# Gate weights spread over the rows by DMA from a stored table instead of by matmuls and ScalarE copies

### What does this kernel compute?

```python
logits = jnp.einsum('bsd,de->bse', xn, Wr) + br
top_vals, top_idx = jax.lax.top_k(logits, K)                       # K = 2
w = jax.nn.softmax(top_vals, axis=-1)
w_full = jnp.einsum('bsk,bske->bse', w, jax.nn.one_hot(top_idx, E, dtype=w.dtype))
y = jnp.zeros(x.shape[:-1] + (DOUT,), x.dtype)
for e in range(E):
    h = jax.nn.gelu(jnp.einsum('bsd,dh->bsh', xn, W1[e]) + b1[e], approximate=False)
    y_e = jnp.einsum('bsh,hd->bsd', h, W2[e]) + b2[e]
    y = y + y_e * w_full[..., e, None]
```

### What was edited?

The gate weights stay f32. They are turned on TensorE by f32 transposes into a table of 16 (L3: 32) rows, which VectorE copies out of three PSUM banks in three steps; each step allows one piece of the table to be stored to DRAM. From there one DMA for each expert and piece reads each of two rows 64 times into one of six SBUF buffers of 128 partitions. The three bf16 parts, the `spread` matmuls, ScalarE's copies, the selector (1,024 columns of the weights) and GpSimd's cutting of b2 are gone. The bias matmul is one f32 matmul instead of three bf16 ones. The expert outputs have three PSUM banks instead of two.

```diff
--- before.py
+++ after.py
@@ -564,7 +564,7 @@
 GT = 128
 TILE_AT = [*range(0, COLS - GT, GT), COLS - GT]
 GTILES = len(TILE_AT)
-T_BANK = 1024
+WEIGHTS_IN = 6
 TURN_AT = {"L0": 8, "L1": 8, "L2": 8, "L3": 12}
 GATE_AT = {"L0": 3, "L1": 4, "L2": 3, "L3": 5}
 GELU_AND_TANH = "gelu_and_others"
...
         c.add(f"rank{e}", e)
...
 
         f = FFN[L]
         E, per, shared = f["E"], f["blocks"], f["shared"]
@@ -1220,29 +1219,27 @@
             ps = lambda name, *shape: ctx.enter_context(nc.psum_tensor(tag + name, [128, *shape], F32))
             sb = lambda name, shape, dt=F32: ctx.enter_context(nc.sbuf_tensor(tag + name, shape, dt))
             hid = [ps(f"hid{k}", 2, PIECE) for k in range(2)]
-            out_e = [ps(f"out{k}", PIECE) for k in range(2)]
-            shared_bank = ps("weight_plain", 2, PIECE)
-            weight, plain = shared_bank[:, 0, :], shared_bank[:, 1, :]
-            LG = shared_bank[:, :, :].rearrange("p a n -> p (a n)")
-            TB = shared_bank.bitcast(BF16)
+            outs = ps("out", 3, PIECE)
+            out_e = [outs[:, k, :] for k in range(3)]
+            plain = ps("plain", PIECE)
+            LG = plain
+            turned_rows = outs
             g = [sb(f"g{k}", [128, 2, WIDEST]) for k in range(ring)]
             product = [sb(f"product{k}", [128, WIDEST]) for k in range(2)]
-            weight_in = [sb(f"weight_in{k}", [128, WIDEST]) for k in range(3)]
+            weight_in = [sb(f"weight_in{k}", [128, WIDEST]) for k in range(WEIGHTS_IN)]
...
-            parts = sb("parts", [GT, GTILES, 3, 32], BF16)
-            identb = sb("identb", [128, 128], BF16)
-            b2_rest, b2_parts = sb("b2_rest", [96, 128]), sb("b2_parts", [96, 3, 128], BF16)
-            logits, step, compared, cleared, b2_step, parts_cut, turned, copied = (
-                sem(n) for n in ("logits", "step", "compared", "cleared", "b2_step", "parts_cut", "turned", "copied"))
-            hidden_ready, activated, multiplied, plain_ready, plain_taken, spread_ready, weight_copied, weighed, summed = (
-                sem(n) for n in ("hidden_ready", "activated", "multiplied", "plain_ready", "plain_taken", "spread_ready",
-                                 "weight_copied", "weighed", "summed"))
+            logits, step, compared, gate_ready, turned, copied = (
+                sem(n) for n in ("logits", "step", "compared", "gate_ready", "turned", "copied"))
+            rows_stored = [sem(f"rows_stored{k}") for k in range(len(WIDE))]
+            weight_loaded = [sem(f"weight_loaded{k}") for k in range(WEIGHTS_IN)]
+            hidden_ready, activated, multiplied, plain_ready, plain_taken, weighed, summed = (
+                sem(n) for n in ("hidden_ready", "activated", "multiplied", "plain_ready", "plain_taken", "weighed", "summed"))
             wide = lambda t: t[:, :].unsqueeze(2).to_broadcast([GT, R, E])
             rank = self.w(f"rank{E}").unsqueeze(1).to_broadcast([GT, R, E])
             bias = (both[:, :] if L == "L1" else self.w(L + "br")[:, 0:E]).unsqueeze(1).to_broadcast([GT, R, E])
-            CLEARED = 2 if E == 8 else 1
+            banks_of = lambda c: -(-WIDE[c][1] // PIECE)
             cols = lambda c: slice(*WIDE[c])
             rows = lambda h: slice(64 * h, 64 * h + 64)
             count = [0]
@@ -1250,20 +1247,23 @@
             with nc.Block() as block:
                 self.phases.clear_before(block)
 
-                @block.gpsimd
-                def _(pool):
-                    if E == 8:
-                        pool.memset(parts[:, :, :, :], 0.0).then_inc(cleared, 1)
-                    pool.tensor_copy(identb[:, :], self.w("ident")).then_inc(cleared, 1)
-                    pool.wait_ge(*self.ffn_loaded[L])
-                    b2 = self.w(L + "b2")[0:96, :]
-                    pool.tensor_copy(b2_parts[:, 0, :], b2).then_inc(b2_step, 1)
-                    pool.wait_ge(b2_step, 1)
-                    pool.tensor_tensor(b2_rest[:, :], b2, b2_parts[:, 0, :], ALU.subtract).then_inc(b2_step, 1)
-                    pool.wait_ge(b2_step, 2)
-                    pool.tensor_copy(b2_parts[:, 1, :], b2_rest[:, :]).then_inc(b2_step, 1)
-                    pool.wait_ge(b2_step, 3)
-                    pool.tensor_tensor(b2_parts[:, 2, :], b2_rest[:, :], b2_parts[:, 1, :], ALU.subtract).then_inc(b2_step, 1)
+                @block.sync
+                def _(sp):
+                    def load(s):
+                        c, e = s // E, s % E
+                        if s >= WEIGHTS_IN:
+                            sp.wait_ge(weighed, s - WEIGHTS_IN + 1)
+                        rows_of = gate_rows[0:2 * E, cols(c)].rearrange("(h e) n -> h e n", h=2)[:, e, :]
+                        sp.dma_start(weight_in[s % WEIGHTS_IN][:, 0:width[c]],
+                                     rows_of.unsqueeze(1).to_broadcast([2, 64, width[c]])).then_inc(weight_loaded[s % WEIGHTS_IN], 16)
+
+                    for c in range(len(WIDE)):
+                        sp.wait_ge(copied, banks_of(c))
+                        sp.dma_start(gate_rows[0:2 * E, cols(c)], gates[0:2 * E, cols(c)]).then_inc(rows_stored[c], 16)
+                    for s in range(len(WIDE) * E):
+                        if s % E == 0:
+                            sp.wait_ge(rows_stored[s // E], 16)
+                        load(s)
 
                 @block.tensor
                 def _(pe):
@@ -1276,13 +1276,6 @@
                                            xn[rows(h), cols(c)], start=True, stop=True)
                         mm.then_inc(hidden_ready, 1)
 
-                    def spread(s):
-                        if s:
-                            pe.wait_ge(weight_copied, s)
-                        c, e = s // E, s % E
-                        pe.matmul(weight[:, 0:width[c]], self.selector[:, 128 * e:128 * e + 128], parts_T[:, cols(c)],
-                                  start=True, stop=True).then_inc(spread_ready, 1)
-
                     def down(u):
                         c, e, n = units[u]
                         pe.wait_ge(activated, u + 1)
@@ -1292,22 +1285,19 @@
                             target, start, stop = plain, u % NB == 0, False
                         else:
                             s, k = turn[u] // per, turn[u] % per
-                            if k == 0 and s >= 2:
-                                pe.wait_ge(weighed, s - 1)
-                            target, start, stop = out_e[s % 2], k == 0, k == per - 1
+                            if k == 0 and s >= 3:
+                                pe.wait_ge(weighed, s - 2)
+                            target, start, stop = out_e[s % 3], k == 0, k == per - 1
                         for h in range(2):
                             mm = pe.matmul(target[rows(h), 0:width[c]], self.w(L + "w2", n * 64, 64), g[u % ring][:, h, 0:width[c]],
                                            start=start, stop=stop)
                         mm.then_inc(multiplied, 1)
 
                     def add_biases(c):
-                        if c == 0:
-                            pe.wait_ge(b2_step, 4)
-                        elif not shared:
+                        if c and not shared:
                             pe.wait_ge(plain_taken, c)
-                        for s in range(3):
-                            mm = pe.matmul(plain[:, 0:width[c]], b2_parts[:, s, :], parts_T[:, cols(c)], start=s == 0 and not shared, stop=s == 2)
-                        mm.then_inc(plain_ready, 1)
+                        pe.matmul(plain[:, 0:width[c]], self.w(L + "b2")[0:2 * E, :], gates[0:2 * E, cols(c)],
+                                  start=not shared, stop=True).then_inc(plain_ready, 1)
 
                     for t in range(GTILES):
                         mm = pe.matmul(LG[:, 2 * E * t:2 * E * t + 2 * E], xn[:, TILE_AT[t]:TILE_AT[t] + GT], self.w(L + "wr"),
@@ -1316,25 +1306,21 @@
                     pe.wait_ge(*self.ffn_loaded[L])
                     for u in range(turn_at):
                         up(u)
-                    pe.wait_ge(parts_cut, 4)
-                    pe.wait_ge(cleared, CLEARED)
+                    pe.wait_ge(gate_ready, 1)
                     for t in range(GTILES):
-                        k, at = TILE_AT[t] // T_BANK, TILE_AT[t] % T_BANK
-                        mm = pe.transpose(TB[0:96, k, at:at + GT], parts[:, t, :, :].rearrange("p s r -> p (s r)"),
-                                          identb[:, :])
-                    mm.then_inc(turned, 1)
+                        k, at = TILE_AT[t] // PIECE, TILE_AT[t] % PIECE
+                        mm = pe.transpose(turned_rows[0:2 * E, k, at:at + GT], w[:, 2 * t:2 * t + 2, :].rearrange("p h e -> p (h e)"),
+                                          self.w("ident"))
+                        if TILE_AT[t] + GT >= min(PIECE * (k + 1), COLS):
+                            mm.then_inc(turned, 1)
                     for u in range(turn_at, ring + 1):
                         up(u)
```

(67 more changed lines are left out.)

### What does the profiler show before the change?

One profiled execution on the slowest core, in us unless ns is written; L12 is line 12 of the kernel. 1 busy time (PEld: TensorE's weight loads), 2 busy tenths in 40 slices (PEclk: granted clock), 3 DMA queues, 4 the chain that ended last, 5 costly groups with the idle time before them and its releaser, 6 DMA issues. The chain is left out here.

```text
span 3005.1 us, 36772 instructions
## 1 busy us (share of the span) xinstructions
PE 2406.2 (80%) x11704; PEld 820.5 (27%) x11704; DVE 2497.0 (83%) x3182; ACT 1439.6 (48%) x2428; POOL 1973.8 (66%) x1485
## 2 busy tenths in 40 slices
PE   5878788787878787877777788777888887789898
PEld 1222222221212121212121222212552535542432
DVE  4999999999999999999999998898765556842545
ACT  4444444444445454545444444433655544655565
POOL 6999999999999999999998988977110000100000
PEclk7999999999999999999999987789879897879999
DMA  4223131323131323232222222311000005200000
GB/s 136 77 77 93 57 98 54 96 57 98 60 90 62 88 62 93 62 107 77 87 78 75 76 57 78 93 52 70 32 0 1 1 27 145 66 4 0 1 0 11
DMA packets 90056, 187.40 MB, mean 62 GB/s; under 512 B 13024, under 2 KB 42592, under 8 KB 89248
## 3 DMA queue, kind: packets, MB, share of 16 engines
q1 hardware_dynamic: 89888, 185.35, 21.2%
HBM read 152.88 MB, written 32.42 MB: 62 GB/s over the span
## 5 line engine op out<-in xcount | busy, mean ns | idle before, releaser
L531 POOL TENSOR_TENSOR ssm_weighed<-ssm_state,ssm_c_rep 128x750 f32<-128x750 f32 (+2 forms) x960 | 1356.8, 1425 | 146.4 <-DVE ssm_state L473 122.7
L426 ACT ACTIVATE work<-work,a_neg 128x750 f32<-128x750 f32 (+2 forms) x960 | 784.0, 818 | 1012.1 <-PE work L269 1004.3
L269 PE MATMUL work<-ssm_stack,selector 96*128 96x512 bf16 (+3 forms) x2986 | 778.9, 344 | 445.5 <-DVE ssm_state L473 413.4
L473 DVE TENSOR_TENSOR_SCAN ssm_state<-work,ssm_dbx 128x750 f32<-128x750 f32 (+2 forms) x1022 | 1012.6, 1046 | 4.2 <-ACT work L426 3.9
L319 PE MATMUL ysum<-ssm_weighed,ssm_weights 128*64 128x375 f32 (+1 forms) x3584 | 844.4, 552 | 0.0
L455 DVE TENSOR_TENSOR ssm_dbx<-work,ssm_b_rep 128x750 f32<-128x750 f32 (+2 forms) x640 | 551.2, 861 | 79.7 <-PE work L269 78.4
L269 PEld LDWEIGHTS work<-ssm_stack,selector 96*128 96x128 bf16 x2986 | 186.8, 99 | 1298.8 <-DVE ssm_state L473 836.5
L473 DVE TENSOR_TENSOR_SCAN ssm_state<-work,ssm_pool_dbx 128x187 f32<-128x187 f32 (+2 forms) x514 | 522.2, 1047 | 6.5 <-ACT work L426 5.4
L521 POOL TENSOR_TENSOR ssm_pool_dbx<-ssm_rows_in,ssm_b_rep 128x750 f32<-128x750 f32 (+2 forms) x320 | 456.2, 1426 | 12.8 <-DMA ssm_rows_in<-dx_rows 12.8
L319 PEld LDWEIGHTS ysum<-ssm_weighed,ssm_weights 128*64 128x64 f32 x3584 | 188.7, 143 | 302.6 <-issue 282.6
L825 POOL MEMSET atL3v<- 128x128 f32 x4 | 0.6, 205 | 137.6 <-POOLq L687 137.6
(11 more groups left out here) (433 smaller groups left out, 2443.7 us busy)
## 6 DMA issues: line engine op xcount, KB each, us to landing
ssm_rows_in<-dx_rows SPq DMA_DIRECT2D x512, 187.5 KB, 3.3
split<-ssm_part SPq DMA_DIRECT2D x60, 281.2 KB, 4.1
ssm_stack<-split SPq DMA_DIRECT2D x30, 562.5 KB, 7.1
ssm_rows_in<-dx_rows SPq DMA_DIRECT2D x44, 187.0 KB, 3.2
ssm_rows_in<-dx_rows SPq DMA_DIRECT2D x84, 93.5 KB, 2.7
skewL<-atL2pad SPq DMA_DIRECT2D x16, 282.0 KB, 3.5
dx_rows<-ssm_val SPq DMA_DIRECT2D x12, 375.0 KB, 3.8
atL2sh<-skewL SPq DMA_DIRECT2D x16, 280.5 KB, 3.0
```

Source lines behind the costliest of these rows:

```text
L269: mm = pe.matmul(work[:, start + a:start + b], selector[:, 128 * (k % 16):128 * (k % 16) + 128], stack[gr.i % 2][k // 16][:, 2 * h + t, a: ...
L426: act.activation(work[:, at:at + gr.width], work[:, at:at + gr.width], ACT.Exp, scale=a_neg[:, PAIRS * gr.layer + k:PAIRS * gr.layer + k + ...
L473: op = dve.tensor_tensor_scan(state[u % RING][:, a:a + gr.L], work[:, at + a:at + a + gr.L], source[:, a:a + gr.L], 0.0, ALU.mult, ALU.add)
L531: pool.tensor_tensor(weighed[u % PAST][:, 0:gr.width], state[u % RING][:, 0:gr.width], repeated(c_rep, gr, h), ALU.mult).then_inc(weighed_ ...
```

### How long did it take before?

| | |
|---|---|
| time, median of 3 runs | 3009.99 us (3006.36 to 3011.43) |
| the profiled execution | 3006.85 us, span 3005.1 us |
| TensorE (PE) busy | 2406.2 us (80%) |
| VectorE (DVE) busy | 2497.0 us (83%) |
| ScalarE (ACT) busy | 1439.6 us (48%) |
| GpSimd (POOL) busy | 1973.8 us (66%) |
| matmuls of `spread` and `add_biases` | bf16, 96 rows to 128, 500 columns |
| DMA queue of the kernel | 185.35 MB, 21.2% of 16 engines' span |

### What did the forecast say?

The prediction took TensorE to bound the experts while the ups last, VectorE afterwards except in L2. Spreads removed saved 24 and 1.3 us, f32 work gave back 5: about -20 us, so 2990 us, range 2982 to 3000.

### Faster or slower?

The kernel now needs 10.5% more time.

The changed kernel takes 3322.59 us (median of 4 runs, 3314.64 to 3334.48) against 3008.18 us for the kernel before, measured beside it. The ratio is 1.105 (95% interval 1.1012 to 1.1089): it is 314 us slower, where about 20 us faster was forecast. The profiled execution took 3314.64 us, span 3312.9 us.

A forecast was written before the change was run, and what follows sets the result against it.

The forecast's parts named there:

- the new DMA trip: Expert stages: store, then load, each near 3.3 us, hidden; a 250 KB load every 2.02 us, six units ahead, keeps up.
- the term that the sum put at nothing: Gate-weight loads in the expert stages: they keep up and the trip is hidden, so the sum has no cost for them.
- The outcome on the slow side that the prediction named: Expert layers: loads late or short of 1.39 us a unit, 30 us or more lost, 3020 us; slower by over 0.2%: 0.06.
- TensorE as the bound, once the loads keep up: Expert rounds while the ups last: TensorE bounds them; without the spread 2.02 us instead of 2.34, 0.32 us less.
- the forecast's terms: Four expert stages: 0.32 us for each of 12, 12, 18, 32 rounds, 1.3 more in L2, about 1.3 a layer given back.
- The terms given back: Each layer's f32 transposes (2.5 to 3 us, partly won back) and bias matmul (0.2 us longer, three times): about 1.3, 5 in all.
- The trip at the start: Start of each expert layer: store then load, near 3.3 us each, hidden behind three TensorE rounds, 6 us, on three output banks.

### Why was the prediction wrong?

**The cause of the measured outcome.** The load of the gate weights was one DMA from two table rows, each read 64 times, so its source had an outer dimension of 2, and it ran on two of the 16 DMA engines. The busy share of the DMA engines in the expert stages was 0.13, two sixteenths, at 50 GB/s, and the trace has two packets under way at once for 155 us of a stretch of 170, and three for the rest; each load took 5.1 to 5.2 us, against the 2.03 us in which TensorE does a unit (one block of 128 hidden rows for 500 columns). 120 loads at that pace lengthen the four expert stages from 440.6 to 755.1 us. With each load replaced by two DMAs, each of one row read 64 times, the share rose to 0.45 and the kernel took 2975.28 us, 347 us less. With the 64 repeats of these two written as 4 by 16, and nothing else changed, four packets were under way at once, the share was 0.26, a step took 2.58 us and the kernel 3054.33 us. Twice the engines halved the step.

The Trainium skill states the rule in "DMA: Bandwidth & Descriptors", section "Why a DMA increments its semaphore by 16 and not by 1": a DMA uses the largest number of engines, up to 16, that divides the size of the slowest dimension larger than 1 on both sides. These runs agree for 2 (share 0.13) and 4 (share 0.26). The section "Rules for kernel authors" of the same page of the Trainium skill also names this trap, an outermost dimension smaller than 16. The first section adds that a DMA issued by GpSimd on fewer than 16 engines takes them from a cursor that moves on. With the single load issued by GpSimd instead of the sync engine the kernel took 2987.18 us at a share of 0.57, which agrees; no run here names the engines.

**The step that failed** is the one on the new DMA trip: "A load of 250 KB every 2.02 us, issued six units ahead, should keep up." The loads came every 5.1 us, and the term that the sum put at nothing cost 347 us, the difference between one DMA for a load and two. The step took the 3.3 us of a 187.5 KB state-space load for the new one, whose shape differs just in what counts: L3's first multiplication waited for its load until 7.4 us after the load's issue (3047.91 to 3055.34). Being six units ahead can't help: it hides a delay, not a pace below the need. A bound from bytes would have passed too, as 250 KB (256,000 bytes) in 2.03 us are 126 GB/s, and the kernel with two loads moved 132.

**The outcome on the slow side that the prediction named had half of the mechanism and the wrong size.** It supposed that loads arrive late or fall short of the 1.39 us a unit of a layer's last units, with some 7 us lost at the start of each layer and a DMA-paced end, 30 us or more in all and 3020 us. DMA did set the pace, but from each stage's first loads on and not at its end alone: a load took 3.1 us more than the 2.03 us of a round in L0, L1 and L3, and in L2, where a load serves two units, 0.8 us more than the 4.2 between its multiplications before. A late start held TensorE nowhere that was looked at (L0 and L3). The loss was ten times the one supposed, 314 us.

**TensorE as the bound, once the loads keep up: right.** The forecast had a round of TensorE, one matmul by W2 and one by W1, take 2.02 us without the matmul that spread the weights, 0.32 us less. With two DMAs for each load rounds took 2.03 us (before 2.34), TensorE was busy 69.64 us of 70 in L3, and in the last units of L0 VectorE multiplied every 1.39 us, as before. The forecast of the sum can be read from that kernel: the four stages are 440.6 - 417.4 = 23.2 us shorter, by 2.5, 4.4, 7.4 and 8.9 us, where the forecast's terms give 12 x 0.32 - 1.3 = 2.5 for L0 and as much for L1, 18 x 0.32 + 1.3 - 1.3 = 5.8 for L2 and 32 x 0.32 - 1.3 = 8.9 for L3. Together that is about 20 us forecast and 23.2 measured. The other 8.4 us of its gain lie outside the changed stages (the spans differ by 31.6 us, the stages by 23.2), 4.6 of them ahead of L0's (the norm ahead of it starts at 2225.9 instead of 2230.5); nothing was run to explain them, and without them the kernel's 2975.28 us would be some 2984, inside the forecast's range. In L0 of that kernel (start, us, engine, line, operation):

```profile
2254.87 1.48 PE L1313 MATMUL fL0out<-xa,fL0w 128*16 128x128 f32 x12
...
2260.60 1.10 PE L1300 MATMUL fL0plain<-gates,xa 16*128 16x500 f32 x2
...
2261.63 1.06 PE L1293 MATMUL fL0out<-fL0g,xa 128*64 128x500 f32 x4
...
2263.66 1.06 PE L1293 MATMUL fL0out<-fL0g,xa 128*64 128x500 f32 x4
...
2265.69 1.06 PE L1293 MATMUL fL0out<-fL0g,xa 128*64 128x500 f32 x4
```

**The terms given back**, some 5 us for f32 work in place of bf16, were sized high in one part: the twelve f32 transposes took 1.49 us, where 2.5 to 3 was estimated (0.87 in bf16 before). The f32 bias matmul took 1.10 us against 0.80 for the three in bf16, 0.3 more where 0.2 was estimated.

**The trip at the start**, a store of the table and then a load, was to be hidden behind TensorE's first rounds. It was, once the loads were spread over more engines: with two DMAs for each load the first multiplication in L0 came at 2262.82, 1.19 us after the first second-layer matmul at 2261.63, and waited for TensorE. The store took 1.6 us to land and a load 2.9, where 3.3 each had been taken. In the kernel as changed VectorE was idle for 2.84 us ahead of L3's first multiplication, until its load had landed, and TensorE went on with its rounds of 2.03 us meanwhile.

### What carries over to other kernels?

Before costing a DMA by its bytes or by another DMA's time, compare the shapes on both sides: the size of the outermost dimension, also one made only of repeats, decided here how many of the 16 engines worked (2 of them 5.1 us for 250 KB, 4 of them 2.6). The sign in a profile is a DMA share that stays at a small number of sixteenths while everything waits for DMAs, beside issues that hold the queue for microseconds. A deep prefetch should be checked for pace first, and only then for delay.

### What did the runs show that was not expected?

- On the sync engine's queue the issue of a load held the queue for 4.99 us when two engines did the work and for 0.60 us when the loads were spread, with twice as many issues. The shape alone doesn't make an issue long: the first two loads of L3 in the changed kernel, with nothing ahead of them, were issued in 0.52 and 0.50 us, the third in 2.85 and the fourth in 5.41. So the long issue was the result of the slow transfers ahead of it.
- The same 250 KB DMA issued by GpSimd took longer to land (9.4 us in the median) and still gave a kernel 335 us faster, since several of them overlapped.
- The rate of a busy DMA engine was lower where more of them worked: 50 GB/s at a share of 0.13 are 24 GB/s for each, 95 GB/s at 0.26 are 23, and 132 GB/s at 0.45 are 18.
- With TensorE waiting for most of each step, its granted clock was 0.57 of full speed in L0's stretch and 0.65 in L3's, means between its levels of 1.2 and 2.4 GHz. The same four matmuls took 1.06 us in some rounds and 1.94 us in others, with 5.1 to 5.3 us from load to load in both, so the lower clock is not what set the pace.
